# Products of a constant matrix in TensorE's waits at three stage heads of an eight-part transformer kernel

## The diff under test

Six runs of products are put into TensorE's program: 28 and 6 around the first turn of the transformer block, 24 ahead of the first table of the expert choice, 72 behind it and 14 behind its first turn, 34 ahead of the first turn of quantised rows. Each multiplies the identity matrix, its bytes read as bf16 (128 x 128 stationary, 256 columns moving), into a PSUM region that nothing reads before the next product with a start there. They wait for nothing.

```diff
@@ transformer_block, TensorE
+            filler = k.ident[:].bitcast(BF16)
+            keep_busy(nc, ps[:, 7, 0:2 * P], filler, 28)
             turn_first(0)
+            keep_busy(nc, ps[:, 7, 0:2 * P], filler, 6)
             for it in range(UNITS + 2):
@@ choice_experts, TensorE
+            filler = k.ident[:].bitcast(BF16)
+            keep_busy(nc, ps[:, 7, 0:2 * P], filler, 24)
             pe.wait_ge(value_ready, 1)
             slots(0)
+            keep_busy(nc, ps[:, 7, 0:2 * P], filler, 72)
             turn(0)
+            keep_busy(nc, ps[:, 7, 0:2 * P], filler, 14)
             slots(1)
@@ int8_feed_forward, TensorE
             ins.then_inc(row_psum, 1)
+            keep_busy(nc, ps[:, 3, 0:2 * P], k.ident[:].bitcast(BF16), 34)
             turn_group(0)
```

## The computation

```python
x = x + _L0_xattn_ref(_layernorm(x, axis=-1), ctx_1024, ...)
...
x = x + _L2_xattn_ref(_layernorm(x, axis=-1), ctx_1024, ...)   # transformer block
x = x + _L2_ffn_ref(_layernorm(x, axis=-1), ...)               # expert choice
x = x + _L3_xattn_ref(_layernorm(x, axis=-1), ctx_1024, ...)
x = x + _L3_ffn_ref(_layernorm(x, axis=-1), ...)               # int8 feed-forward

def _L2_xattn_ref(y, Z, ...):
    sa = attention(y, y, y, causal=True)
    y = layernorm(y + sa, g1, beta1)
    ca = attention(y, Z, Z, causal=False)
    y = layernorm(y + ca, g2, beta2)
    h = jax.nn.relu(jnp.einsum('bsd,df->bsf', y, w1) + b1)
    ff = jnp.einsum('bsf,fd->bsd', h, w2) + b2
    return layernorm(y + ff, g3, beta3)

def _L2_ffn_ref(x, wg, w1, w3, w2):
    xt = x.reshape(bz * slen, dim)
    scores = jax.nn.softmax(xt @ wg, axis=-1)
    top_scores, sel = jax.lax.top_k(scores.T, CAPACITY)         # each of 8 experts chooses 1024 tokens
    token_idx = sel.reshape(-1)
    routed = xt[token_idx] * top_scores.reshape(-1, 1)
    routed = routed.reshape(NUM_EXPERTS, CAPACITY, dim)
    h = jax.nn.silu(jnp.einsum('ecd,edh->ech', routed, w1)) * jnp.einsum('ecd,edh->ech', routed, w3)
    routed_out = jnp.einsum('ech,ehd->ecd', h, w2).reshape(-1, dim)
    return jnp.zeros_like(xt).at[token_idx].add(routed_out)

def _L3_ffn_ref(x, ...):
    xq = _act_fake_quant(x, clip_x[0])
    gate = jnp.einsum('bsh,ih->bsi', xq, _weight_fake_quant(w_gate))
    up = jnp.einsum('bsh,ih->bsi', xq, _weight_fake_quant(w_up))
    h = _act_fake_quant(jax.nn.silu(gate) * up, clip_down[0])
    return jnp.einsum('bsi,hi->bsh', h, _weight_fake_quant(w_down))
```

## Where the time went without the edit

| | before |
|---|---|
| time, median of 3 | 1727.83 us (1719.3 to 1733.56) |
| profiled execution: time, span | 1716.09 us, 1714.3 us |
| mean granted clock of TensorE | 0.924 |
| TensorE busy | 1425.6 us, 83% |
| VectorE busy | 1111.0 us, 65% |
| ScalarE busy | 750.9 us, 44% |
| GpSimd busy | 641.7 us, 37% |

### Its profile

One profiled execution on the slowest core, in us unless ns is written; L12 is line 12 of the kernel. 1 busy time (PEld: TensorE's weight loads), 2 busy tenths in 40 slices (PEclk: granted clock), 3 DMA queues, 4 the chain that ended last, 5 costly groups with the idle time before them and its releaser, 6 DMA issues. The chain is left out here.

```text
span 1714.3 us, 25001 instructions
## 1 busy us (share of the span) xinstructions
PE 1425.6 (83%) x9264; PEld 1188.2 (69%) x9274; DVE 1111.0 (65%) x2443; ACT 750.9 (44%) x1293; POOL 641.7 (37%) x437
## 2 busy tenths in 40 slices
PE   6997769998869999994799997647999899589854
PEld 4786558886459999994577765226878788458622
DVE  7776677976456677773576554575766575477578
ACT  2553534443137676672445333103334343145465
POOL 1551225566024555551132223012566545244200
PEclk9997889999979999997899998878999999799877
DMA  5000000000356777745000000404444443500001
GB/s 185 1 2 5 1 1 1 1 1 1 113 181 200 220 225 223 220 133 137 4 1 1 1 1 0 137 29 133 100 94 98 91 87 50 116 1 1 1 1 49
DMA packets 94174, 121.99 MB, mean 71 GB/s; under 512 B 12300, under 2 KB 79271, under 8 KB 94055
## 3 DMA queue, kind: packets, MB, share of 16 engines
q1 hardware_dynamic: 72935, 91.56, 16.7%
q0 software_dynamic: 21120, 28.85, 9.4%
HBM read 94.95 MB, written 25.43 MB: 70 GB/s over the span
## 5 line engine op out<-in xcount | busy, mean ns | idle before, releaser
L2554 POOL DMA_INDIRECT ch_total<-ch_y,ch_index x64 | 107.6, 1682 | 127.0 <-DVE ch_y L2737 112.1
L1202 POOL DMA_INDIRECT t_total<-t_y,t_index x46 | 99.2, 2157 | 132.4 <-DVE t_y L1321 122.3
L3551 POOL TENSOR_TENSOR L_s<-L_s,L_mx 128x1232 f32<-128x1232 f32 x32 | 76.4, 2389 | 122.0 <-DVE L_mx L3635 122.0
L736 PE MATMUL ch_ps<-ch_hT_hi,ch_w_hi 128*128 128x512 f32 x256 | 104.6, 409 | 12.7 <-DVE ch_hid L2763 9.4
L2674 ACT ACTIVATE ch_silu<-ch_ps 128x512 f32<-128x512 f32 x64 | 38.3, 599 | 171.6 <-PE ch_ps L738 171.6
L736 PE MATMUL t_ps<-t_hT_hi,t_w_hi 128*128 128x256 f32 x368 | 106.9, 290 | 6.0 <-DVE t_w_lo L1309 6.0
L736 PE MATMUL t_ps<-t_w_hi,t_act_hi 128*128 128x256 f32 x368 | 105.8, 288 | 0.0
L737 PE MATMUL t_ps<-t_hT_lo,t_w_hi 128*128 128x256 f32 x368 | 105.8, 287 | 0.0
L738 PE MATMUL t_ps<-t_hT_hi,t_w_lo 128*128 128x256 f32 x368 | 105.7, 287 | 0.0
L738 PE MATMUL t_ps<-t_w_hi,t_act_lo 128*128 128x256 f32 x368 | 104.1, 283 | 0.0
L737 PE MATMUL t_ps<-t_w_lo,t_act_hi 128*128 128x256 f32 x368 | 104.1, 283 | 0.0
(11 more groups left out here) (532 smaller groups left out, 4372.0 us busy)
## 6 DMA issues: line engine op xcount, KB each, us to landing
t_w_in<-in_L_ffn_w1T SPq DMA_DIRECT2D x23, 1024.0 KB, 5.0
t_w_in<-in_L_ffn_w2T SPq DMA_DIRECT2D x23, 1024.0 KB, 5.8
ch_w_in<-in_L_ffn_w SPq DMA_DIRECT2D x24, 512.0 KB, 4.0
x<-in_x SPq DMA_DIRECT2D x4, 512.0 KB, 4.9
t_total<-x SPq DMA_DIRECT2D x1, 2048.0 KB
t_rows<-t2d_h SPq DMA_DIRECT2D x1, 2048.0 KB
x<-t_total SPq DMA_DIRECT2D x8, 256.0 KB, 4.6
tb_w<-in_L_xattn_w SPq DMA_DIRECT2D x2, 1024.0 KB, 10.0
```

Source lines behind the costliest of these rows:

```text
L736: nc.tensor.matmul(out, sh, mh, start=start, stop=False)
L1202: nc.gpsimd.indirect_dma_start(out=total, out_offset=bass.IndirectOffsetOnAxis(ap=index[:, 2 * j + u:2 * j + u + 1], axis=0), in_=y[:, j % ...
L2554: nc.gpsimd.indirect_dma_start(out=total, out_offset=at(s, u), in_=y[:, s % 2, u, :], in_offset=None, compute_op=ALU.add).then_inc(added[s ...
L3551: nc.gpsimd.tensor_tensor(s[:, n % G], s[:, n % G], spread(mx[:, n % G, :], 2, [P, H, KEYS]), ALU.subtract).then_inc(shifted, 1)
```

## Measured

About level: a run takes 0.38% less time than it did.

The changed kernel took 1717.68 us (median of 21), the kernel before beside it 1724.75 us (median of 21). The ratio is 0.9962, with a 95% interval of 0.9947 to 0.9977: about 6.5 us less, between 4.0 and 9.1.

The account below looks back on a forecast made before the run. The prediction took TensorE's half clock after three waits as what the change could improve: 2.5 + 2 + 0.7 - 0.5 = 4.7 us off 1727.8, giving 1723 us, range 1713 to 1733.

Parts of the forecast that it names:

- 2.5 us in the transformer: Transformer head: first turn about 0.5 us, scores up to 1.4, first attention about 1.4, part lost between; taken as 2.5 us.
- 2 in the choice: Head of the expert choice: clock rises about three us earlier, gaining 1.5 us; with faster turn and slots, 2 us.
- 0.7 in the int8 stage: Int8 stage: eight turns take 0.62 us in place of 1.03, VectorE soon sets the pace; taken as 0.7 us.
- 0.5 us for fillers that run over: Taken back: 34 int8 fillers take 6.0 us against a wait of 5.12 us; 28 in the transformer stay hidden; 0.5 us.
- the clock would be high behind the fillers: After the three waits, useful TensorE products would find 2.4 GHz instead of 1.2 GHz.
- the first attention: Transformer, behind the scores: would gain about 1.4 us from the high clock, before losses at vector steps between.
- the forecast's own 6.0 us of fillers: Int8 stage: 34 fillers at about 0.18 us each take 6.0 us, against a wait of 5.12 us.
- The reservation that the 72 fillers end long before the turn: Choice head: the 72 products may end long before the first turn, so that it starts at the low clock again.
- The strongest way to the slower side: Clock doesn't rise during fillers; each costs about 0.21 us, they outlast waits by some 4 us; kernel ends at 1732 us.

Follow-up runs that it names:

- thin products at all six places: All six runs of fillers with the same counts but 2 columns in place of 256, against the kernel before: ratio 0.9971 (0.9953 to 0.999).

## Afterwards

### Why the prediction was right, and where it was not

The forecast was 1723 us against 1727.8, within 1%, with 4.7 us gained because useful products behind three waits would find the high clock: 2.5 us in the transformer, 2 in the choice, 0.7 in the int8 stage, less 0.5 us for fillers that run over. Measured were 6.5 us (ratio 0.9962, interval 0.9947 to 0.9977). The range and the side were right. Of the reason only the head of the choice, 1.2 us, is left at its stage's end in the traces, so most of the agreement of 4.7 with 6.5 us is luck.

- **The main cause of the measured gain is not the clock at the heads, but where the added products put TensorE's program.** Products of 2 columns in the choice alone, which left its head as slow as before (the third of its 64 hid products, VectorE's products of the two halves of the first layer, came after 36.27 us against 36.10), gave a ratio of 0.997 (0.9949 to 0.9991). A single such product at each of the six places gave 1.0006 (0.9985 to 1.0026), and the kernel before against itself 1.0002. The traces show one way in which this works: added products move the moments at which TensorE's instructions are fetched over the DMA engines. In the kernel before, two fetches in succession fall into the gathers of the choice's fifth expert boundary: the rows come 3.29 and 2.34 us after the last issue, where undisturbed ones take 1.8. From the 38th to the 43rd of these hid products the three kernels in which the program had not moved, or by six products, took 27.3 to 28.1 us, the eight in which it moved further 23.3 to 25.6. The changed kernel took 24.8, so 3.0 us (mean of the three less 24.8) of the 4.2 us by which the choice became shorter in the traces (319.1 to 314.9). That a fetch in a gather delays the rows is seen in 14 of 14 cases; that it makes up the larger part of the 6.5 us is argued, as no run moved a fetch alone, and the trace of the kernel with thin products at all six places (0.9971) has no shorter stages to show for its gain.
- The Trainium skill, "Runtime: NRT & Kernel Launch", section "Instruction fetch mechanics", says that a sequencer fetches its instructions in blocks of 16 KiB, that is 256 instructions, through a DMA queue of its own, and calls the cost mostly hidden. The size agrees with the profile (74 packets, 1.21 MB); the cost was hidden from TensorE itself, but not from the gather that shared the DMA engines. No run shows which of the 16 engines the two met on.
- **That the clock would be high behind the fillers** was right. In the transformer the turn took 0.65 us for 1.11 and eight score products 1.58 us for 2.93; in the choice the first layer ran at 1.00 where the stretch had 0.71; in the int8 stage eight turns took 0.61 us for 1.03. The Trainium skill, "TensorE: Matmul & The Clock Gate", section "What's actually happening", has the same two levels, set by how busy the engine has lately been; the trace agrees.
- **The 2.5 us in the transformer failed.** They were read at the head, and the first attention was counted, with up to 1.4 us, among the work that would find the high clock. There 1.85 us were indeed won, but that attention still ran at half clock (2.93 us, as before). But the step from there to the end of the kernel was not checked. By the sixth of eight units the changed kernel had lost 1.5 us again, and the first of its last 32 feed-forward products came 269.44 us after the stage's start, against 269.47. The 32 feed-forward products at the fifth unit took 8.28 us where they took 7.07 (the first line is of before, the second of after):

```profile
938.22 7.07 PE L1849 MATMUL tb_ps<-tb_w,tb_hid 128*128 128x256 f32 x32
```

```profile
936.23 8.28 PE L1849 MATMUL tb_ps<-tb_w,tb_hid 128*128 128x256 f32 x32
```

  The granted clock was 0.50 from 936 to 938 us. It fell after 935 us, behind three us (932 to 935) in which TensorE had been busy for 0.56, 0.47 and 0.83 us. Before, the same hole (0.56, 0.76, 0.53) had no fall behind it. All four kernels with the transformer's fillers lost 1.5 us at one such place, three of them here and one two units later; of the seven without, one lost as much (thin products at all six places). Why the fall came in these four stays open: the same products came earlier in them, and nothing more was tried.
- **The 2 us in the choice were too much.** The head gained 1.2 us at the third hid product (34.88 us against 36.10). The reservation that the 72 fillers end long before the turn was right: they ended 7.00 us early, and the turn took 1.97 us. With 138 of them it took 1.09 us, and the head gained 1.8 us.
- **The int8 stage** kept 0.27 us at its first product of the two halves (21.11 us against 21.38): 0.42 us won at the turn, some lost to 34 fillers that ran past the wait. Forecast were 0.7 less 0.5, where the forecast's own 6.0 us of fillers against a wait of 5.12 would give 0.9 to take back. So the head is right in size. The end is not: the changed kernel took 93.24 us from the stage's first aggregate to the end of the kernel, the one before 91.42. With the transformer's fillers alone it was 93.44, and 90.98 with those of the transformer and of the int8 stage, so the 1.8 us are not the int8 fillers' own; what the stage is worth can't be read from these traces.
- **The traces don't add up to the gain.** 0 in the transformer, 1.2 us at the head of the choice and 3.0 at its boundary are 4.2 us. Against them stand 8.3 us that the untouched seventh part took longer in the trace of the changed kernel (172.74 us against 164.44, at a granted clock of 0.85 against 0.90) and 1.8 us at the end, and so this one execution was 5.6 us longer than the one profiled before. The seventh part scatters by 8.3 us over all eleven traces, so it says nothing against the 21 pairs of times, but it bounds what a sum of stages from single traces can prove.
- The strongest way to the slower side, a clock that stays low through the fillers, did not come about: 28 of them took 5.35 us, 0.19 us each, where 0.21 had been reckoned for that case, and the turn behind them ran at the high clock.

What stays open: the kernels that had the int8 stage's full fillers measured 0.9962, 0.996 and 0.9953, and the three with full fillers and none in that stage 0.9989, 0.9978 and 0.9979. That is some 4 us, which no trace shows: the int8 stage itself gained 0.3 to 0.6 us at its head and took 91.0 to 93.2 us to its end, against 91.4 before. It may be a cause that single traces miss, or scatter; it wasn't settled.

### What to carry to other kernels

Fillers in a wait do raise the clock for what follows. What that is worth has to be read at the end of the stage, not at its head: of 1.85 us won in the transformer 0.16 were left 140 us later. When a change adds or takes away instructions and the time moves by a few tenths of a per cent, time a control that adds as many instructions and does nothing; here products of 2 columns gave most of the gain (0.997 against 0.9962, each within about 0.002). Where rows are gathered just in time, look in the profile for packets of the instruction queue between the issue and the landing. An earlier gather might make the stage indifferent to them; it wasn't tried.

### What the runs showed of the hardware that was not expected

- A fetch of TensorE's instructions that begins in the last half us of the issue of a group of four gathers, or up to 1.0 us behind it, goes with a later use of the rows: 1.92 to 3.29 us in 14 of 14 cases, against 1.71 to 1.90 us in 105 of 108 without one. The packets are about 16 KB (1.21 MB in 74) and come some 21 us apart while TensorE is busy with products of 512 columns.
- Two delays of 1.5 and 0.6 us in a row brought the use of the rows 2.7 us later against the 38th hid product (13.4 us against 10.8 with the transformer's fillers alone), and TensorE's wait grew from 1.98 to 4.81 us. Products at half clock behind that wait (0.63 us in place of 0.39) are not a sign of the delay: ten of them stand behind the 4.81 us, and eight behind the 1.98 us. Where they are missing, in three kernels, the same stretch is 1.5 us shorter.
- In the seventh part, which no change touched, the time at half clock was between 30.7 and 53.1 us in eleven executions, and its length went with it, from 164.4 to 172.7 us (correlation 0.98).
- The same kernel's executions spread over 1717.66 to 1732.01 us (35 of them), with the mean granted clock falling as the time rises (correlation -0.89). Identical code ahead of the transformer took between 794.3 and 799.7 us. A single pair of traces, here 1716.09 and 1721.69 us, can point the other way than 21 pairs of times.
